# Attention step: block-diagonal queries and the last key's row written by transfers in place of GpSimd products

### Which function is being tuned?

```python
q = (xn @ q_w + q_b).reshape(B, T, H, dh)        # B 32, T 32, H 16, dh 32
k = (xfn @ k_w + k_b).reshape(B, N, H, dh)       # N 257
v = (xfn @ v_w + v_b).reshape(B, N, H, dh)
att = jnp.einsum('bthd,bnhd->btnh', q, k) / np.float32(np.sqrt(dh))
w = jax.nn.softmax(att, axis=2)
y = jnp.einsum('btnh,bnhd->bthd', w, v).reshape(B, T, D)
...
h = bar_A * h + (dt * xt)[..., None] * Bt[:, None, :]   # the scan that follows
y = jnp.einsum('bdn,bn->bd', h, Ct) + xt * D_skip
```

### What does the change do?

GpSimd's two products go. q_diag is zeroed once, and four transfers per step write the queries of one sequence into its diagonal blocks. The last key's probabilities are turned straight from the probability tile into one row, and last_row, one row of the last keys' values, is read per step from a copy in DRAM. The BC broadcast is issued from SyncE, in list order behind the wait for the scan's read products, and no longer from GpSimd. Its masks and their setup go too.

```diff
-        own_head = take(HG)
-        own_row = take(B, B)
-        last_prob = take(2, DB, B)
-        last_probT = take(2, D)
+        last_row = take(2, D, rows=1)
+        last_probT = take(2, D, rows=1)
...
+            def load_diag(b, p):
+
+                at_least(sp, s_done, (b - 1) * DB)
+                for j in range(HG):
+                    rows = slice(j * DH, (j + 1) * DH)
+                    sp.dma_start(q_diag[rows, p, :, j, :], qT[rows, :, bass.ds(b * L, L)]).then_inc(qd_loaded[p], 16)
+
+            def load_last_row(b, p):
+
+                at_least(sp, y_done, b - 1)
+                sp.dma_start(last_row[0:1, p, :], lv_dram[bass.ds(b, 1), :]).then_inc(last_row_loaded[p], 16)
+
+            sp.wait_ge(lv_ready, 1)
+            sp.dma_start(lv_dram[:, :], last_v[0:B, :]).then_inc(lv_stored, 16)
+            sp.wait_ge(diag_zero, 1)
+            sp.wait_ge(q_evac, 2 * DB)
+            load_diag(0, 0)
+            sp.wait_ge(lv_stored, 16)
+
             def step(g, r, attend, one, two):
                 b = g * BG + r
                 if attend and not (isinstance(b, int) and b >= B - 2):
 
                     at_least(sp, cT_done[1], b + 1)
                     load_ctx(b + 2, r % 2)
+                if attend and not is_int(b, B - 1):
+                    load_diag(b + 1, 1 - r % 2)
+                if attend:
+                    load_last_row(b, r % 2)
...
                 if r == 2 and one:
 
-                    at_least(sp, BC_loaded, (g - 1) * 16)
+                    at_least(sp, drive_ready, (g - 1) * DB)
                     sp.wait_ge(bcT_ready, g)
                     sp.dma_start(bc_dram[:, :], bcT[:, :]).then_inc(bc_stored, 16)
+                    sp.wait_ge(bc_stored, g * 16)
+                    at_least(sp, read_ready, (g - 1) * DB)
+                    sp.dma_start(BC[:, :, :].rearrange("p n t -> p (n t)"),
+                                 bc_dram.rearrange("n t -> (n t)").unsqueeze(0).to_broadcast([P, 2 * NS * P])).then_inc(BC_loaded, 16)
...
-            pool.memset(own_row[:, :, :], 0.0).then_inc(own_zero, 1)
+            pool.memset(q_diag[:, :, :, :, :], 0.0).then_inc(diag_zero, 1)
...
-            def query_diag(b, p):
-
-                at_least(pool, s_done, (b - 1) * DB)
-                pool.tensor_tensor(q_diag[:, p, :, :, :],
-                                   qT[:, :, bass.ds(b * L, L)].unsqueeze(2).to_broadcast([P, DB, HG, L]),
-                                   own_head[:, :].unsqueeze(1).unsqueeze(3).to_broadcast([P, DB, HG, L]),
-                                   ALU.mult).then_inc(qd_ready, 1)
-
...
-            def last_row(b, p):
-
-                at_least(pool, pT_done[NT], b - 1)
-                pool.wait_ge(prob_ready, (b + 1) * DB)
-                pool.tensor_tensor(last_prob[:, p, :, :], prob[:, p, :, NM:N].to_broadcast([P, DB, B]),
-                                   own_row[:, bass.ds(b, 1), :].to_broadcast([P, DB, B]), ALU.mult).then_inc(lp_ready, 1)
...
-                        query_diag(b + 1, 1 - r % 2)
                         last_column(b + 1, 1 - r % 2)
...
-                if r == 2 and one:
-
-                    at_least(pool, read_ready, (g - 1) * DB)
-                    pool.wait_ge(bc_stored, g * 16)
-                if attend:
-                    last_row(b, r % 2)
...
-                    pool.dma_start(BC[:, :, :].rearrange("p n t -> p (n t)"),
-                                   bc_dram.rearrange("n t -> (n t)").unsqueeze(0).to_broadcast([P, 2 * NS * P])).then_inc(BC_loaded, 16)
-
...
-                act.copy(last_probT[0:B, p, :], Y0[0:B, :]).then_inc(pT_evac[NT], 1)
+                act.copy(last_probT[0:1, p, :], Y0[0:1, :]).then_inc(pT_evac[NT], 1)
...
-            def scores(b, p):
-                pe.wait_ge(qd_ready, b + 1)
+            def scores(b, p, nth):
+                pe.wait_ge(qd_loaded[p], nth * HG * 16)
...
-                pe.wait_ge(lp_ready, b + 1)
-
                 at_least(pe, y_evac, b * HG)
                 for m in range(DB):
-                    ins = pe.transpose(Y0[0:B, m * P:(m + 1) * P], last_prob[:, p, m, :], ident[:, :])
+                    ins = pe.transpose(Y0[0:1, m * P:(m + 1) * P], prob[:, p, m, NM:N], ident[:, :])
...
-            def outputs(b, p):
+            def outputs(b, p, nth):
+                pe.wait_ge(last_row_loaded[p], nth * 16)
...
-                    ins = mm(Y0[:, cols], last_v[:, cols], last_probT[:, p, cols], start=False, stop=True)
+                    ins = mm(Y0[:, cols], last_row[0:1, p, cols], last_probT[0:1, p, cols], start=False, stop=True)
```

More of the change, by code:

```diff
@@ L236, in perceiver_block @@
         yd_dram = nc.dram_tensor("slot_outs", [SLOTS, D], F32, kind="Internal").ap()
+        lv_dram = nc.dram_tensor("last_values", [B, D], F32, kind="Internal").ap()
         bc_dram = nc.dram_tensor("bc_scratch", [2 * NS, P], F32, kind="Internal").ap()
@@ L241, in perceiver_block @@
         ident_ready = sem("ident_ready")
-        own_zero = sem("own_zero")
-        head_mask = sem("head_mask")
+        diag_zero = sem("diag_zero")
         par_loaded = sem("par_loaded")
@@ L277, in perceiver_block @@
         cT_last = sem("cT_last")
-        qd_ready = sem("qd_ready")
+        qd_loaded = [sem(f"qd_loaded{i}") for i in range(2)]
         k_done = sem("k_done")
@@ L287, in perceiver_block @@
         prob_ready = sem("prob_ready")
-        lp_ready = sem("lp_ready")
         pT_done = [sem(f"pT_done{i}") for i in range(NT + 1)]
@@ L298, in perceiver_block @@
         x1_ready = sem("x1_ready")
-        pad_zero = sem("pad_zero")
+        lv_stored = sem("lv_stored")
+        last_row_loaded = [sem(f"last_row_loaded{i}") for i in range(2)]
         bs_done = [sem(f"bs_done{i}") for i in range(2)]
@@ L562, in _ @@
                            decay.rearrange("p n t -> p (n t)")).then_inc(over_zeroed, 16)
[L563 to L575, removed]
             def rstd(dst, src, n, rows, ready, done, count):
@@ L607, in _ @@
             context_rstd(1, 1)
-            pool.wait_ge(head_mask, 3)
-            pool.wait_ge(q_evac, 2 * DB)
             pool.wait_ge(lT_ready, 1)
-            query_diag(0, 0)
             last_column(0, 0)
-            def last_row(b, p):
-                at_least(pool, pT_done[NT], b - 1)
-                pool.wait_ge(prob_ready, (b + 1) * DB)
-                pool.tensor_tensor(last_prob[:, p, :, :], prob[:, p, :, NM:N].to_broadcast([P, DB, B]),
-                                   own_row[:, bass.ds(b, 1), :].to_broadcast([P, DB, B]), ALU.mult).then_inc(lp_ready, 1)
             def step(g, r, attend, one, two):
@@ L645, in step @@
                     pool.tensor_tensor(du, dt, qT[:, :, bass.ds((g - 1) * P, P)], ALU.mult).then_inc(du_ready, 1)
-            pool.wait_ge(own_zero, 2)
             each_slot(pool, step)
@@ L758, in _ @@
             dve.wait_ge(lv_done, 1)
-            dve.wait_ge(pad_zero, 2)
             dve.tensor_copy(last_v[0:B, :], R0[0:B, :]).then_inc(lv_ready, 1)
@@ L1144, in step @@
                     at_least(act, pT_done[NT], b - 1)
-                    at_least(act, lp_ready, b - 1)
                     for m in range(DB):
@@ L1182, in _ @@
             act.wait_ge(over_zeroed, 16)
-            act.wait_ge(pad_zero, 2)
             context_out(0, 0)
@@ L1402, in step @@
                 if attend:
-                    scores(b, p)
+                    scores(b, p, g * 2 + (r // 2 + 1))
                     if not is_int(b, 0):
-                        outputs(b - 1, 1 - p)
+                        outputs(b - 1, 1 - p, g * 2 + (r + 1) // 2)
                 elif is_int(b, B):
                     prob_transpose(B - 1, 1)
-                    outputs(B - 1, 1)
+                    outputs(B - 1, 1, B // 2)
                 if r == 1 and one:
```

### Where does the old version spend its time?

How to read it: one execution, slowest core, us unless ns; L and a number is a source line. 1 busy time by engine, 2 the same in 40 slices (tenths; PEclk the granted TensorE clock), 3 DMA queues, 4 the chain that set the end, 5 groups by cost and what they waited for, 6 DMA issues and landing times.

```text
span 1513.6 us, 19765 instructions
## 1 busy us (share of the span) xinstructions
PE 1267.8 (84%) x6502; PEld 963.1 (64%) x6503; DVE 958.1 (63%) x1395; ACT 741.0 (49%) x1741; POOL 205.1 (14%) x227
## 2 busy tenths in 40 slices
PE   2899988789787897878966568979999999999990
PEld 1466666566565666566644223429989998899980
DVE  7233358888787787888779893124546645476664
ACT  1244567566665666656754541013444544455550
POOL 5011112212222121221210003000000000000004
PEclk9999999999898998989986788999999999999995
DMA  5000020200202002020013103222546646367655
GB/s 206 21 21 22 22 77 11 78 22 12 77 10 77 21 11 76 10 77 11 1 56 116 56 0 118 97 84 84 161 147 206 185 145 186 122 205 230 187 158 184
DMA packets 134121, 135.90 MB, mean 90 GB/s; under 512 B 6530, under 2 KB 108212, under 8 KB 132916
## 3 DMA queue, kind: packets, MB, share of 16 engines
q1 hardware_dynamic: 129300, 106.21, 22.6%
q0 software_dynamic: 4768, 29.00, 5.2%
HBM read 122.47 MB, written 12.71 MB: 89 GB/s over the span
## 4 chain that ended last, share of the span: by engine, by line
PE 62%; DVE 19%; issue 8%; ACT 5%; POOL 4%; DMA 1%; DVEq 0%; POOLq 0%; ACTq 0%; SPq 0%
PE T L1474 10%; PE K L1474 9%; PE K L1296 7%; PE S L1482 7%; DVE work L825 7%; PE K L1304 6%; PE S L1314 3%; DVE work L778 2%; DVE work L867 2%; PE T L1360 2%; PE Y L1482 2%; PE K L1250 2%; PE K L1360 2%; DVE work L818 2%; PE R L1395 2%
## 5 line engine op out<-in xcount | busy, mean ns | idle before, releaser
L1296 PE MATMUL K<-work 128*128 128x257 f32 x768 | 191.0, 406 | 49.8 <-ACT work L1075 49.7
L978 DVE TENSOR_TENSOR w_part<-ffn,w_part 128x1536 fp32r<-128x1536 f32 x91 | 159.6, 1755 | 91.2 <-ACT w_part L1202 90.7
L1296 PEld LDWEIGHTS K<-work 128*128 128x128 f32 x768 | 151.4, 204 | 78.8 <-ACT work L1075 56.4
L1304 PE MATMUL K<-work 128*128 128x512 f32 x384 | 170.1, 592 | 0.0
L1474 PE MATMUL T<-xgT,w_part 128*128 128x256 f32 (+1 forms) x1056 | 157.4, 299 | 10.2 <-issue 6.8
L1474 PEld LDWEIGHTS T<-xgT,w_part 128*128 128x128 f32 x1056 | 150.0, 191 | 20.7 <-issue 12.4
L1112 ACT ACTIVATE work<-work 128x124 f32<-128x124 f32 x512 | 151.1, 385 | 12.3 <-DVE work L825 10.1
L1474 PE MATMUL K<-xgT,w_part 128*128 128x256 f32 (+1 forms) x1056 | 155.3, 296 | 0.0
L836 DVE TENSOR_REDUCE work<-S 128x1 f32<-128x257 f32 x128 | 53.6, 423 | 150.0 <-PE S L1314 149.0
L1202 ACT CAST w_part<-ffn 128x1536 fp32r<-128x1536 f32 x91 | 133.9, 1476 | 27.0 <-PE Y L1482 26.8
L1474 PEld LDWEIGHTS K<-xgT,w_part 128*128 128x128 f32 x1056 | 146.1, 190 | 0.0
(11 more groups left out here) (207 smaller groups left out, 1933.2 us busy)
## 6 DMA issues: line engine op xcount, KB each, us to landing
ffn<-in_L_ffn_Wg SPq DMA_DIRECT2D x91, 256.0 KB, 2.9
ffn<-in_L_ffn_Wu SPq DMA_DIRECT2D x91, 256.0 KB, 3.2
ffn<-in_L_ffn_Wd SPq DMA_DIRECT2D x91, 256.0 KB, 3.7
work<-bc_scratch POOLq DMA_DIRECT2D x8, 2048.0 KB, 7.5
work<-in_ctx SPq DMA_DIRECT2D x32, 384.0 KB, 3.1
ffn<-slot_rows SPq DMA_DIRECT2D x9, 768.0 KB, 4.9
slot_outs<-y_out SPq DMA_DIRECT2D x8, 512.0 KB, 3.5
x_sb<-in_x SPq DMA_DIRECT2D x2, 1024.0 KB, 7.8
```

The lines of the kernel that those rows point to most:

```text
L978: dve.tensor_tensor(w_part[:, c % WS, 1, :, :], w_raw[:, c % WS, :, :], w_part[:, c % WS, 0, :, :], ALU.subtract).then_inc(w_low, 1)
L1296: ins = mm(KV[m % 2][:, 0:N], k_w_sb[:, c, m * P:(m + 1) * P], ctxT[:, p, c, 0:N], start=(c == 0), stop=(c == CB - 1))
L1304: ins = mm(KV[n % 2][:, :], ctxT[:, p, c, n * P:(n + 1) * P], v_w_sb[:, c, :], start=(c == 0), stop=(c == CB - 1))
```

### What were the times without the change?

| | |
|---|---|
| time, median of 3 (lowest to highest) | 1517.63 us (1516.54 to 1518.15) |
| profiled execution, its span | 1515.36 us, 1513.6 us |
| granted TensorE clock, mean | 0.937 |
| busy: PE, DVE, ACT, POOL | 1267.8, 958.1, 741.0, 205.1 us |
| POOL L618 (last_prob), L596 (q_diag), L604 (last column) | 32 x 1601 ns, 32 x 1164 ns, 32 x 338 ns |
| DMA load of a context (L446), 384 KB | 3.1 us from issue to landing |

### Faster or slower?

Run time went up by 2.2%.

| | before | after |
|---|---|---|
| time, median of 4 (lowest to highest) | 1517.09 us (1515.61 to 1518.15) | 1549.84 us (1549.42 to 1550.16) |
| ratio after / before, 95% interval | | 1.0216 (1.0199 to 1.0234) |
| span of the profiled execution | 1513.6 us | 1548.2 us |
| busy: PE, DVE, ACT, POOL | 1267.8, 958.1, 741.0, 205.1 us | 1335.6, 936.0, 742.0, 109.8 us |
| granted TensorE clock, mean | 0.937 | 0.926 |

The kernel became 2.2% slower. GpSimd lost nearly half of its busy time and VectorE 22 us, as meant, but TensorE, which runs as many product instructions as before (6502), is busy 68 us longer.

A forecast was written before the change was run, and what follows sets the result against it. No one engine was taken to bound all four attention steps of a tile; VectorE bounds the step at 600 us. Six tiles x 0.55 = 3.3 us gained, other terms nothing, gave 1514.5 us, range 1508 to 1523.

The forecast's parts named there:

- the last-row products keep their count on TensorE, so both should cost nothing: On TensorE, the last key's products keep their number, and the query transfers run a step ahead; claimed cost of both: nothing.
- GpSimd's product holds up VectorE's skip addition: GpSimd's query product overlaps VectorE's skip addition, 0.90 us against 0.35 us without it; 0.55 us expected back per step.
- the step it was priced for: The step at 600 us, one of four per tile, where VectorE is the limit and saved VectorE time counts.
- Six tiles at 0.55 us: The shorter skip addition counts once per tile, in the VectorE-bound step: six tiles x 0.55 = 3.3 us gained.
- The context load behind the broadcast in SyncE's queue comes 2.4 us late, inside idle time: VectorE's statistics start 2.4 us late, within 2.85 us idle before scores plus 0.55 us; no loss, about 1 us spare.
- The strongest way to slower: Context load needs its own 3.1 us behind the broadcast, or both move slower: 12 us lost, some 1526 us; slower 0.26.
- The query transfers run ahead and cost nothing: The new query transfers run a step ahead of their use and should cost nothing.

### Why was the prediction wrong?

The main cause: the last product of each output block contracts one row, between products that contract 128. Each change of rows costs TensorE about 0.18 us, 1.44 us in an attention step, and in the step of a tile in which TensorE's clock is low, the low clock lasts longer. With the same change padded to 128 rows (zeros in the other 127 rows, the padded kernel in what follows) the kernel took 1509.7 us in place of 1549.8 us, so the short product is worth 40 us, by both ways together. The forecast was 1514.5 us.

- **The step that failed: "the last-row products keep their count on TensorE, so both should cost nothing"** (both: these products and the query transfers). Their count and columns are kept; the number of rows was not looked at. With one row the four output blocks of a step took 4.12 us, with 128 rows 2.68 us. The kernel before with 32 rows in that product and nothing else changed went from 1517.1 to 1533.3 us, with one row to 1536.0 us; in both a block took 1.06 us and not 0.67 us. With the 1-row products set in pairs, so that rows change four times and not eight, the four blocks took 3.45 us and the kernel 1532.4 us.
- **A second way to the loss, also not foreseen, and the larger one: the clock.** In the one step of a tile in which TensorE pauses for VectorE, the granted clock falls to 0.50. In the padded kernel it was at 0.50 for about 3.4 us and back at 1.00 before the end of the outputs; in the change it was at 0.50 for about 10.2 us, and the outputs took 7.30 us (644.12 to 651.42 us) in place of 4.23 us (613.97 to 618.20 us). In the kernel before with one row, a tile in which the clock stayed at 1.00 took 94.9 us, no longer than one of the padded kernel (95.4 us), and its neighbour, in which it fell, 101.1 us. So in the tiles beside the scan the loss is nearly all time at 1.2 GHz and not the changes of rows themselves. That the short products draw the low clock out is shown, as the padded kernel differs in nothing else but zeros written once at its start; why they do is not.
- **Where it adds up.** The profiled executions of the change and of the padded kernel differ by 39.9 us. Counted from the first output product of one step to that of the next, the first eleven of the 32 steps took 241.0 against 228.1 us, 12.9 us more; in five of them it is 1.5 us each, as the changes of rows are paid in full there. The five steps with the low clock took 129.2 against 102.2 us, 27.0 us more. In a tile beside the scan (100.2 against 95.4 us) the 1.44 us of the outputs ahead of the pause is not lost: the pause for VectorE is that much shorter, 2.38 us in the change and 3.87 us in the padded kernel.
- **GpSimd's product holds up VectorE's skip addition: right, and near in size in the step it was priced for.** The addition took 0.35 us and no longer 0.90 us. Six tiles at 0.55 us were to bring 3.3 us. In the padded kernel, which keeps all of the change but the short products, the step that waits for VectorE was 0.49 us shorter (23.06 against 23.55 us on the average of five tiles, between the starts of TensorE's products that make the values). The whole tile gained less, 95.03 against 95.33 us. Yet the whole gain was more, 7.4 us (ratio 0.9952, 0.9936 to 0.9969), because the first tile beside the scan took 2.1 us less and the last 1.5 us less, which the sum didn't have. Most of that is the clock: behind equal pauses (2.31 and 8.39 us), twelve product instructions for the keys took 4.46 us before and 3.14 us padded in the first tile, 5.31 and 4.24 us in the last, with less time at 0.50 in the padded kernel. No run ties this to a part of the change, so this share of the gain has to be called luck. (The forecast's own sum, 1517.6 less 3.3 us, gives 1514.3 and not 1514.5 us.)
- **The context load behind the broadcast in SyncE's queue comes 2.4 us late, inside idle time: right.** In the change the context released VectorE 8.7 us after the issue of the broadcast (602.59 to 611.26 us), where 7.5 and about 1 us had been reckoned. VectorE waited 2.27 us for it in the change and 2.16 us in the padded kernel, and after that still 1.80 and 1.78 us for TensorE's scores; the padded kernel is faster than before with that wait in it. The strongest way to slower was sought here, in SyncE's order, and so in the wrong place.
- **The query transfers run ahead and cost nothing: borne out** as far as the runs go, since the padded kernel has all of them and is faster than before.

The page "TensorEngine Tiling (Array Packing)" of the Trainium skill says under "Key Properties" that changing the tiling mode, and not just the tile, drains TensorE. The runs fit that: 32 rows and 1 row cost alike, and half the changes cost half, 0.77 us against 1.44 us. That the array runs such products in another mode is argued from the page; no row names a mode.

The page "TensorE: Matmul & The Clock Gate" of the Trainium skill says under "Why this matters for your kernels" that a single product of 32 rows takes as long as one of 128. For such a product between 128-row products the traces don't bear that out: a block took 1.06 us and not 0.67 us, and the measurement decides; by the kernel with the 1-row products in pairs, the time goes with the changes of rows.

### What carries over to other kernels?

When an edit keeps the count and the columns of TensorE's products but changes how many partitions one of them contracts, price the sequence and not the product: fewer rows saved nothing here, and a short product between full ones cost 0.18 us at each change of rows, twice per block. A row that is left over can stay in a tile of 128 rows that is zeroed once; the zero rows cost no time here. And a saving on one engine is best tried by itself: the useful part of this change, 7.4 us, was hidden under a loss of 40 us from a line that looked like a tidying up. Where an engine's clock can fall, look at how long it stays low as well: two thirds of this loss came that way, in five steps of 32.

### What did the runs show of the hardware that was not expected?

- Products of 1 and of 32 rows cost the same among 128-row products (1.06 us a block, against 0.67 us), and the cost went with the number of changes of rows, 0.18 to 0.19 us each at the full clock.
- Behind nearly equal pauses (3.00 and 2.96 us) of one execution, the granted clock stayed at 1.00 in one tile and was 0.50 in the next, and the tiles took 94.9 and 101.1 us. With the short products the low clock, where it came fully, lasted through all four output blocks and beyond (about 10.2 us in one tile of the change); with 128 rows it was back before their end (about 3.4 us). What decides whether it falls stays open.
